# Raw rows gathered ahead for every second edge group, and a node stage's centring moved to VectorE

## The chip, the cores and the metric

One core of a Trainium2 chip runs the whole program in one launch. Its engines each work through a queue of their own, in order, and meet at semaphores: TensorE (PE; PEld is its weight load), VectorE (DVE), ScalarE (ACT), GpSimd (POOL) and SyncE (SP, which here only issues transfers). POOL issues all indirect DMAs (row gathers and scatters by index). The metric is the device time of one launch in microseconds, lower is better.

## The reference, cut to what matters

50000 nodes with 64 features, 50000 edges sorted by destination. Two residual graph layers, each behind a layer norm with ReLU:

```python
h = jnp.maximum(_layernorm(x), 0.0)
# first edge layer; row = src, col = dst
Wh = h @ W + b
Wr, Wc = Wh[row], Wh[col]
sim = sum(Wr * Wc) / max(|Wr| * |Wc|, 1e-8)
base = adj_v * softplus(deg_coeff[0] * deg_v + deg_coeff[1]) * (row != col)
prop_pos = segment_sum((base * relu(sim))[:, None] * Wc, row)
prop_neg = segment_sum((base * -relu(-sim))[:, None] * Wc, row)
x = x + softplus(scale) * (c[0] * prop_pos + c[1] * prop_neg + c[2] * Wh)
...
# second edge layer: an MLP on (x_i, x_j) per edge, summed by destination, then an MLP per node
```

So in the first edge layer every edge reads two rows of Wh, that of its source (any node) and that of its destination (near its neighbours', as the edges are sorted), and adds one row to its source's sum.

## The kernel before

The program runs in stages: a prepare block; first node stage; first edge layer; second node stage (layer norm of the new x); second edge layer; last node stage. The first node stage, the first edge layer and the second node stage share one block, so each engine goes from one to the next as its own waits allow.

**Prepare** loads the edges' indices and weights as rows, turns them into columns on TensorE, and keeps the column indices as integers in `edge_i` (L383). It also makes constants.

**First node stage** (`node_phase0`, L551): 49 blocks of 1024 nodes, 8 rows to a partition, in 8 buffer slots. SP loads x; DVE sums each row (`dve_total`, L499) and scales it to a mean (L504); POOL subtracts it (`pool_centre`, L513); ACT squares, DVE sums the squares, ACT takes the root, DVE the reciprocal; h is made partly by DVE (5 of 8 row slices, L546), partly by ACT (3 slices, L540), as `SPLIT` says. TensorE turns h and multiplies by W; ACT copies the product (Wh), DVE adds x1 = x + mix*Wh (L608), SP stores both tables. Between its centrings POOL gathers raw rows of x by source index into `ahead` (L618): 24 groups x 4 tiles = 96 gathers, at a rate of 1 or 2 per block.

**First edge layer** (`edge_*`, layer 0): 98 groups of G = 4 tiles of 128 edges, in 4 slots. Since edges are sorted by destination, the destination rows lie in a window of the table: SP loads the window, DVE makes a one-hot matrix (`lookup`, L1317), and TensorE selects the rows by multiplication (`find`, L1529). The source rows lie anywhere. POOL gathers them from the table Wh (L1267, one DMA for each tile), except in groups 3, 7, ... 95 (`is_ahead`, s == 3): there the raw rows in `ahead` are normalized, turned and multiplied by W inside the layer (`norm_ahead`, `turn_ahead`, `multiply_ahead`, spread over four steps), and ACT copies the result into `ends` (L1447). In POOL's order the 12 gathers of four groups are spread as 3 a step.

With both rows DVE takes the dot products (`compare`), ACT the norms, DVE weighs (`weigh`, L1368), ACT and DVE split each message into three bf16 parts (ACT `high`, L1474; DVE `leave`, L1381; ACT `mid`, L1478; DVE `low`, L1386), TensorE sums messages of equal source within a group (`sums`, L1577), ACT copies the sums, and POOL scatters them by adding into x1 (L1292, four DMAs a group). A scatter first waits until that of the group before it has landed:

```python
if s:
    pool.wait_ge(t.added[s - 1], 16 * G * (k + 1))
```

Orders are written out by `rounds_of_blocks`: in every step an engine runs its list of parts, each for the group that lies so many steps back. In the edge layer these are, for POOL, gather 0 and scatter -3; for DVE indices 0, leave and low -5, compare -4, match -3, lookup -2, address and weigh -4, norm_ahead -2; for ACT mid -3, norms -2, sums -3, found -1, high -2, turned_ahead -1, norm_ahead 0; for TensorE sums -3, multiply_ahead -1, find 0, turn_ahead -1. DVE's `indices` (L1310) for a group waits until the rows of the group four earlier are there.

Of the kernel before, what the change touches and what calls it, by code (L numbers as in the profile page):

```python
# [34 lines left out]
AHEAD = ESLOTS - 1  # L35
# [4 lines left out]
AHEADS = GROUPS // ESLOTS  # L40
# [73 lines left out]
def build(nc, x, src, dst, edge_weight, edge_weight_n2, W, b, deg_coeff, coeff_param, scale_param,  # L114
          mW1, mb1, mW2, mb2, uW1, ub1, uW2, ub2, out):
    ctx = ExitStack()
    with ctx:
# [44 lines left out]
        prepare(nc, c, tabs, src, dst, edge_weight, edge_weight_n2, W, b, deg_coeff, coeff_param,  # L162
                scale_param, mW1, mb1, mW2, mb2, uW1, ub1, uW2, ub2)
        first_phases(nc, c, tabs, x, sb)
# [7 lines left out]
def prepare(nc, c, tabs, src, dst, edge_weight, edge_weight_n2, W, b, deg_coeff, coeff_param,  # L172
            scale_param, mW1, mb1, mW2, mb2, uW1, ub1, uW2, ub2):

    with ExitStack() as ctx:
# [42 lines left out]
        rel_ready, rel_turned = sem("rel_ready"), sem("rel_turned")  # L218

        with nc.Block() as block:  # L220
            @block.sync
            def _(sp):

                sp.wait_ge(pads_made, 4)
                for i, (rows, arr) in enumerate(((rows_i[:, 0], src), (rows_i[:, 1], dst),
                                                 (rows_f[:, 2], edge_weight),
                                                 (rows_f[:, 3], edge_weight_n2))):
                    whole = FULL * P * P
                    sp.dma_start(rows[:, 0:FULL, :],
                                 arr[0:whole].rearrange("(c q e) -> q c e", q=P, e=P)).then_inc(rows_loaded, 16)  # L230
                    sp.dma_start(rows[0:REST_T, FULL, :],
                                 arr[whole:whole + REST_T * P].rearrange("(q e) -> q e", e=P)).then_inc(rows_loaded, 16)
                    sp.dma_start(rows[REST_T:REST_T + 1, FULL, 0:REST_E],
                                 arr[whole + REST_T * P:E].rearrange("(q e) -> q e", q=1)).then_inc(rows_loaded, 16)

                sp.wait_ge(rows_ready, 1)
# [13 lines left out]
            def _(act):  # L250
# [17 lines left out]
                act.wait_ge(rows_loaded, 12 * 16)  # L268
# [13 lines left out]
            def _(pool):  # L282
# [26 lines left out]
                nc.gpsimd.memset(c["eps_ln"][:], EPS_LN).then_inc(pool_made, 1)  # L309

            @block.tensor
            def _(pe):

                pe.wait_ge(pool_made, 8)
                pe.wait_ge(rows_ready, 1)
                for i in range(4):
                    for ch in range(CHUNKS):
# [24 lines left out]
            def _(dve):  # L342
                steps = Steps(dve, dve_steps)
                dve.wait_ge(rows_loaded, 12 * 16)
                for i in range(2):
                    steps.mark(nc.vector.tensor_copy(rows_f[:, i, 0:FULL, :], rows_i[:, i, 0:FULL, :]))
                steps.mark(nc.vector.tensor_copy(rows_f[0:LAST_T, 0, FULL, :], rows_i[0:LAST_T, 0, FULL, :]))
# [32 lines left out]
                flat = lambda a: a.rearrange("p g j -> p (g j)")  # L380
                for i in range(2):
                    steps.mark(nc.vector.tensor_copy(flat(ef[:, i, 0:GROUPS, :]), c["bank"][i][:, 0:TC]))
                    steps.mark(nc.vector.tensor_copy(flat(c["edge_i"][:, i, 0:GROUPS, :]), c["bank"][i][:, 0:TC]))  # L383
# [38 lines left out]
def rounds_of_blocks(eng, parts, slots=0, blocks=0):  # L422
# [18 lines left out]
    with eng.Fori(first, full) as k:  # L441
        steps(k)
    for k in range(full, full + first + 1):
        steps(k)
# [36 lines left out]
class LayerNorm:  # L481
# [25 lines left out]
    def pool_centre(self, pool, s, k):  # L507
        pool.wait_ge(self.mean_ready, count(s, k))
        if began(k):
            pool.wait_ge(self.h_ready, count(s, k, SLOTS))  # L510
            if self.h_act_ready:
                pool.wait_ge(self.h_act_ready, count(s, k, SLOTS))
        self.nc.gpsimd.tensor_tensor(rows(self.xc[s][:]), rows(self.x[s][:]), by_row(self.mean[s][:]),  # L513
                                     ALU.subtract).then_inc(self.xc_ready, 1)
# [36 lines left out]
def node_phase0(nc, c, tabs, x, slots):  # L551
# [7 lines left out]
    SPLIT = R // 2 + 1  # L559
# [30 lines left out]
    def vector(dve):  # L590
        def mean(s, k):
            ln.dve_total(dve, s, k)
            ln.dve_mean(dve, s, k)
# [17 lines left out]
        rounds_of_blocks(dve, [(-2, squares), (0, mean), (-6, add_x), (-2, normed)])  # L611

    def gpsimd(pool):
        rows_ahead = [(g, j) for g in range(AHEADS) for j in range(G)]

        def gather_ahead(start, end):
            for g, j in rows_ahead[start:end]:
                pool.indirect_dma_start(  # L618
                    out=c["ahead"][:, g, j, :], out_offset=None, in_=x,
                    in_offset=bass.IndirectOffsetOnAxis(ap=c["edge_i"][:, 0, ESLOTS * g + AHEAD, j:j + 1], axis=0),  # L620
                ).then_inc(c["ahead_in"], 16)
# [57 lines left out]
def first_phases(nc, c, tabs, x, sb):  # L679
# [3 lines left out]
    with ExitStack() as early:  # L683
        c["ahead"] = early.enter_context(nc.sbuf_tensor("ahead", [P, AHEADS, G, D], FP32))
# [413 lines left out]
class AheadBuffers:  # L1098


    def __init__(self, c, slots):
        def buf(name, shape):
            return slots.bufs(f"ahead_{name}", shape, 1)[0]
# [3 lines left out]
        self.total, self.mean, self.ssq, self.std, self.rstd = (  # L1107
            buf(n, [P, G]) for n in ("total", "mean", "ssq", "std", "rstd"))
        (self.total_ready, self.mean_ready, self.xc_ready, self.sq_ready, self.ssq_ready, self.std_ready,
         self.rstd_ready, self.h_ready, self.turned, self.hT_ready, self.wh_done, self.copied) = (  # L1110
            slots.sem(f"ahead_{n}") for n in ("total_ready", "mean_ready", "xc_ready", "sq_ready", "ssq_ready", "std_ready",
                                              "rstd_ready", "h_ready", "turned", "hT_ready", "wh_done", "copied"))

    def due(self, s, k, at):

        return s == at and (not isinstance(k, int) or k < AHEADS)

    def row(self, k):
        return self.rows[:, bass.ds(k, 1), :, :].rearrange("p g j d -> p (g j) d")
# [8 lines left out]
class EdgeBuffers:  # L1128
    def __init__(self, c, slots, layer, early=False):
        def bufs(name, shape, dt=FP32):  # L1130
            return slots.bufs(name, shape, ESLOTS, dt)

        self.src_at = layer
# [67 lines left out]
    def is_ahead(self, s, near):  # L1201

        return near and self.layer == 0 and s == AHEAD

    def all_gathered(self, eng, s, k, near):

        if self.is_ahead(s, near):
            eng.wait_ge(self.ahead.copied, k + 1)
            return
        eng.wait_ge(self.gathered[s], 16 * G * (1 if near else 2) * (k + 1))  # L1210
# [7 lines left out]
def edge_loads(nc, sp, c, tabs, t, layer, near):  # L1218
# [33 lines left out]
    rounds_of_blocks(sp, [(0, load)] + [(0, clear)] * clears, ESLOTS, GROUPS)  # L1252
# [4 lines left out]
def edge_pool(nc, pool, c, tabs, t, layer, near):  # L1257
# [14 lines left out]
    def gather(s, k):  # L1272
        if layer == 0 and near:
            last = isinstance(k, int) and k * ESLOTS + s == GROUPS - 1
# [21 lines left out]
    rounds_of_blocks(pool, [(0, gather), (-3, scatter)], ESLOTS, GROUPS)  # L1296
# [4 lines left out]
def edge_vector(nc, dve, c, t, layer, near):  # L1301
# [98 lines left out]
    def norm_ahead(s, k):  # L1400
        a = t.ahead
        if a.due(s, k, 0):
            if not began(k):
                dve.wait_ge(c["ahead_in"], 16 * AHEADS * G)
            nc.vector.tensor_reduce(a.total[:], a.row(k), AX.X, ALU.add).then_inc(a.total_ready, 1)
            dve.wait_ge(a.total_ready, k + 1)
            nc.vector.tensor_scalar(a.mean[:], a.total[:], 1.0 / D, None, ALU.mult).then_inc(a.mean_ready, 1)
            dve.wait_ge(a.mean_ready, k + 1)
            nc.vector.tensor_tensor(a.split(a.xc), a.row(k), a.by_row(a.mean), ALU.subtract).then_inc(a.xc_ready, 1)
        if a.due(s, k, 1):  # L1410
            dve.wait_ge(a.sq_ready, k + 1)
            nc.vector.tensor_reduce(a.ssq[:], a.split(a.sq), AX.X, ALU.add).then_inc(a.ssq_ready, 1)
# [370 lines left out]
```

## Time and profile before

| | us |
|---|---|
| median of 3 runs | 2255.3 (2253.9 to 2256.5) |
| profiled execution, its own time | 2259.9 |
| its span in the trace | 2258.1 |
| busy: PE / DVE / ACT / POOL | 1571.7 / 1505.1 / 820.1 / 1608.8 |
| scatters in the first edge layer, POOL (L1292) | 629.3, 392 of 1605 ns |
| gathers in the first edge layer, POOL (L1267) | 289.5, 296 of 978 ns |
| raw gathers in the first node stage, POOL (L618) | 94.1, 96 of 980 ns |

The profile is of one execution; times in it are counted from the start of its span. Busy is the time in which an engine executed an instruction (of a DMA issued by POOL, the time of issuing it, not that of the transfer). An engine's idle time is put down to what released it; "issue" means that it waited for nothing that the profile shows.

### The profile page before, as it was taken

What the parts mean: (1) busy time and instruction counts of PE and PEld (TensorE: products, weight loads), DVE (VectorE), ACT (ScalarE), POOL (GpSimd) and SP (SyncE); (2) the same over time, 40 slices, a digit from 0 to 9 for tenths busy, and PEclk for the clock granted to TensorE, in tenths of its full rate; (3) what the DMA queues carried; (4) which work ended last, traced back from release to release, by engine and by line L of the source; (5) the groups of instructions that cost most, each with busy time, mean ns of one, the idle gap of its engine ahead of it and who ended that gap; (6) DMA issues with size and microseconds to landing.
All of it is one profiled execution on the core that took longest, in us unless ns stands there. A gap on an engine that the chain in (4) does not pass through costs nothing. (4 is left out here: it accounts for less than half of the span.)

```text
span 2258.1 us, 53146 instructions
## 1 busy us (share of the span) xinstructions
PE 1571.7 (70%) x13771; PEld 1298.6 (58%) x13771; DVE 1505.1 (67%) x5885; ACT 820.1 (36%) x3189; POOL 1608.8 (71%) x1364
## 2 busy tenths in 40 slices
PE   3774866666666666666666640049999999989998
PEld 2553766665666666665666640037788888863333
DVE  5885766666666666666666646948888888873333
ACT  3775323232233223232233223723333333334443
POOL 4887688888888888888888878557777777732222
PEclk9888555555555555555555555569999999999999
DMA  3776644444444454444454524765555555516665
GB/s 96 251 241 213 143 91 87 92 86 84 85 91 88 89 90 88 91 87 85 82 96 84 89 20 139 257 172 122 126 125 122 127 126 122 125 41 177 178 177 152
DMA packets 355230, 273.14 MB, mean 121 GB/s; under 512 B 94720, under 2 KB 298704, under 8 KB 355152
## 3 DMA queue, kind: packets, MB, share of 16 engines
q1 hardware_dynamic: 271530, 233.22, 35.6%
q0 software_dynamic: 81536, 38.61, 15.9%
q8 instruction: 29, 0.48, 0.1%
q10 hardware_dynamic: 2086, 0.43, 0.1%
q14 instruction: 49, 0.40, 0.1%
HBM read 206.75 MB, written 65.34 MB: 120 GB/s over the span
## 5 line engine op out<-in xcount | busy, mean ns | idle before, releaser
L1292 POOL DMA_INDIRECT x<-e_sums,e_to x392 | 629.3, 1605 | 141.3 <-issue 116.0
L1529 PE MATMUL bank<-e_window,e_onehot 128*128 128x64 f32 x2352 | 526.9, 423 | 171.8 <-DVE e_onehot L1317 153.8
L1529 PEld LDWEIGHTS bank<-e_window,e_onehot 128*128 128x128 f32 x2352 | 509.0, 331 | 190.2 <-issue 127.4
L936 POOL DMA_INDIRECT e_near_source<-h,e_near_ids x392 | 395.7, 1009 | 130.5 <-issue 105.4
L1267 POOL DMA_INDIRECT e_ends<-wh,e_ids x296 | 289.5, 978 | 91.8 <-issue 88.7
L1577 PE MATMUL bank<-e_parts,e_same 128*128 128x64 bf16 x2940 | 173.7, 241 | 220.1 <-DVE e_parts L1386 220.1
L1577 PEld LDWEIGHTS bank<-e_parts,e_same 128*128 128x128 bf16 x2940 | 165.5, 131 | 236.6 <-issue 236.6
L1046 PE MATMUL bank<-e_near_to_edge,e_near_window 128*64 128x128 f32 x2352 | 149.8, 278 | 151.1 <-DMA e_near_window<-h 151.1
L1046 PEld LDWEIGHTS bank<-e_near_to_edge,e_near_window 128*64 128x64 f32 x2352 | 133.5, 140 | 152.5 <-issue 152.2
L1310 DVE COPY e_ids<-edge_i 128x8 int32 (+1 forms) x98 | 17.8, 184 | 297.3 <-DMA e_ends<-wh,e_ids 296.6
L1334 DVE SCALAR_TENSOR_TENSOR e_same<-e_owners,e_ef,bank 128x512 bf16<-128x512 f32 (+3 forms) x392 | 191.5, 545 | 7.1 <-DVE e_ef L1325 4.4
L1671 POOL TENSOR_TENSOR n_x<-n_x,ub_row 128x512 f32<-128x512 f32 x49 | 62.0, 1266 | 183.8 <-DMA n_x<-x 183.8
L1019 ACT ACTIVATE e_near_hid<-bank,mb_col 128x512 f32<-128x512 f32 x98 | 67.4, 687 | 331.4 <-PE bank L1066 306.9
L1317 DVE TENSOR_SCALAR e_onehot<-e_rel,in_window 128x512 f32<-128x512 f16 x294 | 135.8, 518 | 13.1 <-DMA e_rel<-rel 13.1
L995 DVE TENSOR_TENSOR agg_sb<-bank,agg_sb 128x194 f32 x392 | 137.7, 351 | 1.7 <-PE bank L1089 0.6
L957 DVE TENSOR_SCALAR e_near_to_edge<-e_near_rel,in_window 128x512 f32<-128x512 f16 x294 | 125.8, 483 | 5.1 <-DMA e_near_rel<-rel 4.9
L1474 ACT CAST e_parts<-bank 128x256 bf16<-128x256 f32 x98 | 36.5, 372 | 250.6 <-DVE bank L1368 250.6
L618 POOL DMA_INDIRECT ahead<-in_x_dram,edge_i x96 | 94.1, 980 | 45.7 <-POOLq L220 24.1
L1478 ACT CAST e_parts<-bank 128x256 bf16<-128x256 f32 x98 | 36.5, 373 | 244.5 <-DVE bank L1381 244.4
L1089 PE MATMUL bank<-e_near_to_node,e_near_parts 128*64 128x194 bf16 x2352 | 117.9, 249 | 3.3 <-DVE e_near_parts L979 3.3
L1089 PEld LDWEIGHTS bank<-e_near_to_node,e_near_parts 128*64 128x64 bf16 x2352 | 96.6, 110 | 35.6 <-DVE agg_sb L995 16.3
L964 DVE TENSOR_SCALAR e_near_to_node<-in_span,rel_col 128x388 bf16<-128x388 f16 x392 | 113.8, 333 | 0.0
(175 smaller groups left out, 3225.6 us busy)
## 6 DMA issues: line engine op xcount, KB each, us to landing
e_window<-wh SPq DMA_DIRECT2D x392, 96.0 KB
e_near_window<-h SPq DMA_DIRECT2D x392, 96.0 KB
e_owners<-ends SPq DMA_DIRECT2D x98, 256.0 KB, 3.0
n_x<-x SPq DMA_DIRECT2D x98, 256.0 KB, 3.1
n_x<-in_x_dram SPq DMA_DIRECT2D x49, 256.0 KB, 2.9
wh<-n_wh SPq DMA_DIRECT2D x49, 256.0 KB, 2.1
x<-n_x SPq DMA_DIRECT2D x49, 256.0 KB, 2.6
e_rel<-rel SPq DMA_DIRECT2D x98, 128.0 KB, 3.3
```

What stands on the lines that cost most here:

```text
L936: pool.indirect_dma_start(out=t.source[s][:, j, :], out_offset=None, in_=tabs["h1"], in_offset=bass.IndirectOffsetOnAxis(ap=t.ids[s][:, j: ...
L957: nc.vector.tensor_scalar(t.to_edge[s % 2][:, w, :], t.rel[s][:], c["in_window"][:, w:w + 1], None, ALU.is_equal).then_inc(t.to_edge_ready, 1)
L964: nc.vector.tensor_scalar(t.to_node[s % 2][:, j], c["in_span"][:], c["rel_col"][:, bass.ds(ESLOTS * k + s, 1), j:j + 1].rearrange("p a j - ...
L995: nc.vector.tensor_tensor(here, sums, here, ALU.add).then_inc(t.agg_ready, 1)
L1046: last = nc.tensor.matmul(bank[s % 2][half:half + D, j * P:(j + 1) * P], t.window[s][:, j, w, :], t.to_edge[s % 2][:, w, j * P:(j + 1) * P ...
L1089: last = nc.tensor.matmul(to[odd * D:(odd + 1) * D, j % 2 * HALF:(j % 2 + 1) * HALF], t.parts[s % 2][:, part, j, :], t.to_node[s % 2][:, j ...
L1267: pool.indirect_dma_start(out=t.ends[s][:, j, at, :], out_offset=None, in_=gathered_tab, in_offset=bass.IndirectOffsetOnAxis(ap=t.ids[s][: ...
L1292: pool.indirect_dma_start(out=added_tab, out_offset=bass.IndirectOffsetOnAxis(ap=t.to[s][:, j:j + 1], axis=0), in_=t.sums[s][:, j, :], in_ ...
L1317: last = nc.vector.tensor_scalar(t.onehot[s][:, w, :], t.rel[s][:], c["in_window"][:, w:w + 1], None, ALU.is_equal)
L1334: nc.vector.scalar_tensor_tensor(t.same[s][:, same_block(j, j):same_block(j, G - 1) + 1, :].rearrange("p b i -> p (b i)"), t.owners[s][:, ...
L1529: last = nc.tensor.matmul(bank[FIND_BANKS[s]][:, j * D:(j + 1) * D], onehot, window, start=w == 0, stop=w == WK - 1)
L1577: last = nc.tensor.matmul(bank[6 + s % 2][:, i * D:(i + 1) * D], t.same[s][:, same_block(j, i), :], t.parts[s][:, part, j, :], start=j == ...
```

## The change

- The groups whose source rows come from raw x are now 3, 5, 7, ... 95: 47 instead of 24, so 188 raw gathers instead of 96, and 204 gathers from Wh in the edge layer instead of 296. In POOL's order they are 2 a step (group 1, which is odd but not ahead, has its four in a step, and so has group 97).
- The first 14 raw gathers are issued in the prepare block, as soon as the source indices are columns; for that the source ids are loaded, turned and cast ahead of the others. The remaining 174 stand without a break in the first node stage.
- In the first node stage the centring leaves POOL. DVE does it as total * (-1/64) + x, in one operation, and the mean is no longer made. h is split 4 slices to 4 (5 to 3 before).
- In the edge layer the normalization of an ahead group is the same in form, without a mean, with two sets of its small buffers, and begins anew every second step instead of every fourth.
- One round more is written out at the end of the edge layer's loops (`plain`).

```diff
-AHEAD = ESLOTS - 1
+AHEAD_FIRST, AHEAD_EVERY = 3, 2
...
+EARLY = 14
+AHEADS = (GROUPS - 1 - AHEAD_FIRST) // AHEAD_EVERY
...
+def gather_ahead(pool, c, x, start, end):
+    for n in range(start, end):
+        pool.indirect_dma_start(
+            out=c["ahead"][:, n // G, n % G, :], out_offset=None, in_=x,
+            in_offset=bass.IndirectOffsetOnAxis(
+                ap=c["edge_i"][:, 0, AHEAD_FIRST + AHEAD_EVERY * (n // G), n % G:n % G + 1], axis=0),
+        ).then_inc(c["ahead_in"], 16)
...
+                pool.wait_ge(src_taken, 1)
+                gather_ahead(pool, c, x, 0, EARLY)
...
+                dve.wait_ge(src_loaded, 3 * 16)
+                nc.vector.tensor_copy(rows_f[:, 0, 0:FULL, :], rows_i[:, 0, 0:FULL, :]).then_inc(src_ready, 1)
...
+                dve.wait_ge(cols_done, 1)
+                nc.vector.tensor_copy(flat(c["edge_i"][:, 0, 0:GROUPS, :]), c["bank"][0][:, 0:TC]).then_inc(src_taken, 1)
...
-    def pool_centre(self, pool, s, k):
-        pool.wait_ge(self.mean_ready, count(s, k))
+    def dve_centre(self, dve, s, k):
+        dve.wait_ge(self.total_ready, count(s, k))
...
-        self.nc.gpsimd.tensor_tensor(rows(self.xc[s][:]), rows(self.x[s][:]), by_row(self.mean[s][:]),
-                                     ALU.subtract).then_inc(self.xc_ready, 1)
+        self.nc.vector.scalar_tensor_tensor(rows(self.xc[s][:]), by_row(self.total[s][:]), -1.0 / D, rows(self.x[s][:]),
+                                            ALU.mult, ALU.add).then_inc(self.xc_ready, 1)
...
-    SPLIT = R // 2 + 1
+    SPLIT = R // 2
...
-        rounds_of_blocks(dve, [(-2, squares), (0, mean), (-6, add_x), (-2, normed)])
+        rounds_of_blocks(dve, [(-2, squares), (0, total), (-6, add_x), (0, centre), (-2, normed)])
...
-        gather_ahead(0, 6)
-        for n in range(BLOCKS):
-            ln.pool_centre(pool, n % SLOTS, n // SLOTS)
-            gather_ahead(6 + 8 * n // 5, 6 + 8 * (n + 1) // 5)
-        gather_ahead(6 + 8 * BLOCKS // 5, len(rows_ahead))
+        gather_ahead(pool, c, x, EARLY, AHEADS * G)
...
-        return s == at and (not isinstance(k, int) or k < AHEADS)
+        return (s - at) % 2 == 0 and (not isinstance(k, int) or 0 <= self.nth(s, k, at) < AHEADS)
...
-            share = AHEAD * G // ESLOTS
-            for n in range(share * s, G * (s + 1) if last else share * (s + 1)):
-                gather_rows(n // G, k, n % G)
+            for n in range(2 * s, 2 * s + 2):
+                gather_rows(AHEAD_EVERY * (n // G), k, n % G)
+            if s % AHEAD_EVERY and not t.is_ahead(s, k, near):
+                for j in range(G):
+                    gather_rows(s, k, j)
...
-            if not began(k):
+            if isinstance(n, int) and n == 0:
                 dve.wait_ge(c["ahead_in"], 16 * AHEADS * G)
```

## Rows read from the trace of the kernel before

**Rows 1.** Windows of two stages: length; busy us by engine; clock, DMA share, GB/s.
```profile
29.30:217.90 188.60, 119.52 (x637) 86.26 (x637) 141.62 (x346) 124.40 (x344) 155.23 (x145) 0.87 0.68 224
...
217.90:1370.00 1152.10, 740.73 (x5460) 698.33 (x5460) 721.54 (x3571) 339.35 (x2056) 918.84 (x688) 0.50 0.48 87
```

**Rows 2.** POOL's groups, first edge layer: busy us, mean ns | idle before.
```profile
L1292 POOL DMA_INDIRECT x<-e_sums,e_to x392 | 629.3, 1605 | 141.3 <-issue 116.0 <-DVE e_to L1398 12.8 <-DMA x<-e_sums,e_to 8.3
...
L1267 POOL DMA_INDIRECT e_ends<-wh,e_ids x296 | 289.5, 978 | 91.8 <-issue 88.7 <-DMA x<-e_sums,e_to 3.0
```

**Rows 3.** Waits from 300 to 1300 us: who waited for whom, total, times, longest.
```profile
DVE e_ids L1310 <- DMA e_ends<-wh,e_ids: 286.9, 65, 5.0
```

**Rows 4.** POOL in the first node stage: ns min/median/max, first and last start.
```profile
L618 POOL DMA_INDIRECT ahead<-in_x_dram,edge_i x96: 943/967/1373, 29.3 to 215.2; - x96
...
L513 POOL TENSOR_TENSOR n_xc<-n_x,n_mean x49: 1045/1067/1586, 36.7 to 196.7; 128x512 f32<-128x512 f32 x49
```

**Rows 5.** Timeline of POOL, entry to edge layer: start, duration, operation, [idle before].
```profile
217.92 0.94 POOL L1267 DMA_INDIRECT e_ends<-wh,e_ids  x1 [1.81 <-issue]
```

**Rows 6.** Timeline of the prepare block, DVE's first copy.
```profile
8.35 0.63 DVE L346 CAST rows_f<-rows_i 128x384 f32<-128x384 int32 x2 [8.24 <-DMA rows_f<-in_edge_weight_n_dram]
```

**Rows 7.** DVE's add of x1; ScalarE's slices of h (60 to 210 us).
```profile
L608 DVE SCALAR_TENSOR_TENSOR n_x<-n_wh,mix,n_x x49: 739/751/1612, 52.5 to 209.5; 128x512 f32<-128x512 f32 x49
...
L540 ACT ACTIVATE n_h<-n_xc,n_rstd 128x64 f32<-128x64 f32 x129 | 35.6, 345 | 0.0
```

**Rows 8.** Timeline of POOL in the middle of the edge layer.
```profile
706.34 0.95 POOL L1267 DMA_INDIRECT e_ends<-wh,e_ids  x1 [0.30 <-issue]
...
719.15 1.62 POOL L1292 DMA_INDIRECT x<-e_sums,e_to  x1 [0.39 <-issue]
```

**Rows 9.** The same stretch on TensorE, ScalarE and DVE.
```profile
701.85 5.39 PE L1529 MATMUL bank<-e_window,e_onehot 128*128 128x64 f32 x24 [2.20 <-DVE e_onehot L1317]
...
707.70 0.37 ACT L1499 COPY e_ahead_hT<-bank 128x256 f32<-128x256 f32 x1 [3.27 <-PE bank L1589]
...
708.92 0.26 DVE L1310 COPY e_ids<-edge_i 128x8 int32 x1 [4.90 <-DMA e_ends<-wh,e_ids]
...
709.95 0.42 DVE L1386 SCALAR_TENSOR_TENSOR e_parts<-bank,e_parts 128x256 bf16<-128x256 f32 x1 [0.44 <-ACT e_parts L1478]
...
716.46 0.41 DVE L1405 TENSOR_REDUCE e_ahead_total<-ahead 128x4 f32 x1
...
717.45 0.16 DVE L1310 COPY e_ids<-edge_i 128x8 int32 x1
...
718.39 0.42 DVE L1386 SCALAR_TENSOR_TENSOR e_parts<-bank,e_parts 128x256 bf16<-128x256 f32 x1 [0.44 <-issue]
...
723.01 3.24 PE L1529 MATMUL bank<-e_window,e_onehot 128*128 128x64 f32 x14 [1.53 <-DVE e_onehot L1317]
```

**Rows 10.** Timeline of the first 20 us of the edge layer.
```profile
225.34 0.41 DVE L1405 TENSOR_REDUCE e_ahead_total<-ahead 128x4 f32<-128x256 f32 x1
...
233.29 0.22 DVE L1350 SCALAR_TENSOR_TENSOR e_prod<-e_ends,bank 128x64 f32<-128x64 f32 x1 [2.69 <-ACT e_sq L1435]
...
245.62 1.64 POOL L1292 DMA_INDIRECT x<-e_sums,e_to  x1 [12.80 <-DVE e_to L1398]
```

**Rows 11.** Timeline of POOL, last scatters, no gathers between.
```profile
1337.53 1.56 POOL L1292 DMA_INDIRECT x<-e_sums,e_to  x1 [0.31 <-issue]
...
1341.57 1.56 POOL L1292 DMA_INDIRECT x<-e_sums,e_to  x1 [2.48 <-DMA x<-e_sums,e_to]
```

**Rows 12.** Landing of two last scatters (321.08, 1208.82), then all after 1320 us.
```profile
DMA to landing us min/median/max: 3.5/3.5/3.5
...
DMA to landing us min/median/max: 4.2/4.2/4.2
...
DMA to landing us min/median/max: 3.1/3.2/3.5
```

More of the change, by code:

```diff
@@ L440, in rounds_of_blocks @@
         steps(k)
-    with eng.Fori(first, full) as k:
+    with eng.Fori(first, full - plain) as k:
         steps(k)
-    for k in range(full, full + first + 1):
+    for k in range(full - plain, full + first + 1):
         steps(k)
@@ L590, in vector, with total, centre @@
     def vector(dve):
-        def mean(s, k):
+        def total(s, k):
             ln.dve_total(dve, s, k)
-            ln.dve_mean(dve, s, k)
+        def centre(s, k):
+            ln.dve_centre(dve, s, k)
         def squares(s, k):
@@ L676, in node_phase0, with first_phases @@
     return sync, vector, gpsimd, scalar, tensor
-def first_phases(nc, c, tabs, x, sb):
+def first_phases(nc, c, tabs, x, sb, early):
     before, done = c["sems"], Semaphores(nc)
     c["done"] = done
-    with ExitStack() as early:
-        c["ahead"] = early.enter_context(nc.sbuf_tensor("ahead", [P, AHEADS, G, D], FP32))
+    with early:
         c["sems"] = done
@@ L1102, in buf, with nth, own, row @@
         def buf(name, shape):
[L1103 removed]
+            return slots.bufs(f"ahead_{name}", shape, 2)
         self.rows = c["ahead"]
         self.xc, self.sq, self.h, self.hT = (buf(n, [P, G * D]) for n in ("xc", "sq", "h", "hT"))
[L1107 to L1109 removed]
+        self.total, self.ssq, self.std, self.rstd = (
+            buf(n, [P, G]) for n in ("total", "ssq", "std", "rstd"))
+        (self.total_ready, self.xc_ready, self.sq_ready, self.ssq_ready, self.std_ready,
          self.rstd_ready, self.h_ready, self.turned, self.hT_ready, self.wh_done, self.copied) = (
[L1111 removed]
+            slots.sem(f"ahead_{n}") for n in ("total_ready", "xc_ready", "sq_ready", "ssq_ready", "std_ready",
                                               "rstd_ready", "h_ready", "turned", "hT_ready", "wh_done", "copied"))
     def due(self, s, k, at):
[L1116 to L1119 removed]
+        return (s - at) % 2 == 0 and (not isinstance(k, int) or 0 <= self.nth(s, k, at) < AHEADS)
+    def nth(self, s, k, at):
+        return ESLOTS // 2 * k + (s - at) // 2
+    def own(self, s, at, a):
+        return a[(s - at) // 2 % 2]
+    def row(self, s, k, at):
+        return self.rows[:, bass.ds(self.nth(s, k, at), 1), :, :].rearrange("p g j d -> p (g j) d")
     def split(self, a):
@@ L1131, in bufs @@
             return slots.bufs(name, shape, ESLOTS, dt)
+        self.plain = 1 - layer
         self.src_at = layer
@@ L1199, in end_rows, with is_ahead @@
         return self.ends[s][:, j, end, :]
-    def is_ahead(self, s, near):
-        return near and self.layer == 0 and s == AHEAD
+    def is_ahead(self, s, k, near):
+        among = not isinstance(k, int) or 0 <= ESLOTS * k + s - AHEAD_FIRST < AHEAD_EVERY * AHEADS
+        return near and self.layer == 0 and s % AHEAD_EVERY == AHEAD_FIRST % AHEAD_EVERY and among
     def all_gathered(self, eng, s, k, near):
-        if self.is_ahead(s, near):
-            eng.wait_ge(self.ahead.copied, k + 1)
+        if self.is_ahead(s, k, near):
+            eng.wait_ge(self.ahead.copied, self.ahead.nth(s, k, AHEAD_FIRST) + 1)
             return
-        eng.wait_ge(self.gathered[s], 16 * G * (1 if near else 2) * (k + 1))
+        times = 1 if near and self.layer == 0 and s % AHEAD_EVERY else k + 1
+        if near and self.layer == 0 and s % AHEAD_EVERY and k:
+            times = 2
+        eng.wait_ge(self.gathered[s], 16 * G * (1 if near else 2) * times)
 def same_block(j, i):
@@ L1294, in scatter @@
                 in_=t.sums[s][:, j, :], in_offset=None, compute_op=ALU.add).then_inc(t.added[s], 16)
-    rounds_of_blocks(pool, [(0, gather), (-3, scatter)], ESLOTS, GROUPS)
+    rounds_of_blocks(pool, [(0, gather), (-3, scatter)], ESLOTS, GROUPS, t.plain)
     for s in range(ESLOTS):
@@ L1444, in found @@
             act.wait_ge(t.ends_used, count(s, k, ESLOTS, ESLOTS))
-        if t.is_ahead(s, near):
-            act.wait_ge(t.ahead.wh_done, k + 1)
+        if t.is_ahead(s, k, near):
+            act.wait_ge(t.ahead.wh_done, t.ahead.nth(s, k, AHEAD_FIRST) + 1)
             nc.scalar.copy(t.ends[s][:, :, t.src_at, :],
@@ L1497, in turned_ahead @@
         if a.due(s, k, 2):
-            act.wait_ge(a.turned, k + 1)
-            nc.scalar.copy(a.hT[:], bank[AHEAD_BANK][:, 0:G * D]).then_inc(a.hT_ready, 1)
+            act.wait_ge(a.turned, a.nth(s, k, 2) + 1)
+            nc.scalar.copy(a.own(s, 2, a.hT)[:], bank[AHEAD_BANK][:, 0:G * D]).then_inc(a.hT_ready, 1)
     if layer == 0:
@@ L1584, in turn_ahead @@
         if a.due(s, k, 2):
-            pe.wait_ge(a.h_ready, k + 1)
-            if began(k):
-                pe.wait_ge(a.copied, k)
+            n = a.nth(s, k, 2)
+            pe.wait_ge(a.h_ready, n + 1)
+            if not isinstance(n, int) or n > 0:
+                pe.wait_ge(a.copied, n)
             for q in range(G // 2):
-                last = nc.tensor.transpose(bank[AHEAD_BANK][:, q * P:(q + 1) * P], a.h[:, q * P:(q + 1) * P], c["ident"][:])
+                last = nc.tensor.transpose(bank[AHEAD_BANK][:, q * P:(q + 1) * P],
+                                           a.own(s, 2, a.h)[:, q * P:(q + 1) * P], c["ident"][:])
             last.then_inc(a.turned, 1)
```

97 lines of the change are left out of this document (48 added, 49 removed).

## The prediction

> **What bounds the kernel now.** I read the busy time by stage first. The reader is to see two stages: the first node stage, 188.6 us, in which POOL, DVE and ACT are all busy for about two thirds or more, and the first edge layer, 1152 us, half of the whole span, in which POOL alone is near full (918.8 us busy) [rows 1]. Next the instruction groups of POOL in the edge layer: 392 scatters of 1.605 us and 296 row gathers of 0.978 us, with an issue gap of some 0.30 us ahead of nearly every one [rows 2]. (1.605+0.30)x4 + (0.978+0.30)x3.02 = 11.5 us for a group of four tiles; times 98 that is 1125 us, so the layer is POOL's queue and little else. The waits say the same from the other side: over 1000 us of the layer DVE waited 286.9 us for gathered rows to land [rows 3]. So an indirect DMA taken out of POOL's queue in this layer is worth its 1.28 us, until something else takes over.
>
> In the node stage 96 raw gathers run from 29.3 to 215.2 us and 49 centrings (median 1.07, up to 1.59 us) stand between them [rows 4]. That these gathers end just where the edge layer's first one starts, 217.92 [rows 5], is no accident to be kept: more of them will end later.
>
> **The change part by part.**
>
> *Prepare.* Fourteen raw gathers move here. The loads of all index rows have landed when DVE starts at 8.35 [rows 6]; source ids come first now, so POOL has them no later than about 11 us, and 14 x 1.27 = 18 us end by 29, where POOL stood waiting until 29.3 [rows 4]. Costed at nothing: POOL's idle time until then hides it. Without that cover it would be 18 us. DVE only changes the order of the same copies, with one wait for TensorE between; between -1 and +2 us, I take 0.
>
> *Node stage, POOL.* The 49 centrings leave, and 174 raw gathers remain (47 groups x 4, less 14). Back to back they cost 0.967+0.30 = 1.27 us: 29.3 + 174x1.27 = 250.3, and with the 1.8 us that POOL took to enter the edge layer, less one gap [rows 4, 5], its first gather there stands at 251.8, against 217.92: **+33.9 us**. By the 0.94 us of an unhindered one [rows 5] it is 5 us less.
>
> *Node stage, the rest.* It is hidden behind those gathers. The add of x1 starts from 52.5 to 209.5 us, 49 times: 3.27 us a block [rows 7]. DVE gets the centring, an operation of 512 elements from two SBUF operands like that add, so 0.75 us, and loses the mean and a slice of h; ACT gets one more slice of h, 0.345 us [rows 7]. A block then takes between 3.27 and, if all of the 0.75 is exposed, 4.02 us; the last add stands at 245.5 at the latest (52.5 + 48x4.02), still ahead of the last raw gather. Cost 0; if a block took more than 4.1 us, each 0.1 us beyond would cost 5.
>
> *Start of the edge layer.* DVE's third step now waits for all 188 raw gathers. The last starts at 29.3 + 173x1.27 = 249.0. From an edge gather's start at 706.34 to DVE's release at 708.92 is 2.58 us [rows 8, 9], so DVE goes on at 251.6. Before, from that point (225.34) to the first scatter (245.62) took 20.3 us, of which 2.7 were a wait for squares [rows 10] that will have been computed long before, as windows and one-hots no longer wait for anything. First scatter at 251.6 + 17.6 = 269.2 instead of 245.6: **+23.6 us** (this contains the 33.9).
>
> *Edge layer.* Twelve gathers precede the first scatter in both kernels (before: three in each of four steps; after: two in each, and four of group 1, which is no ahead group). Behind it 284 become 192: 92 x 1.28 = **-117.8 us**.
>
> *What is late next.* A group's scatter waits on POOL until the last scatter of the group before it has landed. Now three gathers lie between and cover it; two remain. Without any, start to start takes 1341.57 - 1337.53 = 4.04 us [rows 11] with landings of 3.2 [rows 12]: landing plus 0.84. With two gathers the queue arrives after 1.56+0.30+2x1.28 = 4.42 us, so a landing over 3.58 us stalls. Of 44 last scatters between 321 and 1301 us whose landing the trace holds, 20 took 3.2 to 3.5, four 3.6, six 3.7, eight 3.8, four 3.9 and two 4.2 (the first and a slowest one are in rows 12). The excess sums to 5.1 us, 0.115 a group: x 97 = **+11 us**. Bounds: 0, and 0.5 a group (+48) if all landings were as slow as the slowest.
>
> *DVE, ACT and TensorE in the edge layer* have 47 ahead groups to normalize rather than 24. That is no matter of busy time but of a chain through two steps, and it comes out close to POOL's pace. In an odd step ACT waits, in its order, for the turned rows, which TensorE makes only behind that step's find; ACT's `mid`, for which DVE's `low` waits, stands behind it. Lengths [rows 9]: low (709.95) to the next ids (717.45) 7.50, of which 0.99 is ahead work (from 716.46); after, an even step has 0.8 for total and centring (no mean) and some 0.6 for reciprocal and h (estimate from the 0.42 of `low`, of the same size): 7.9. Ids to low 0.94, low to the next find 4.62 (718.39 to 723.01). From the find (701.85) to the end of hT's copy (708.07) 6.22, then std and mid, about 0.65 (estimate from the 0.37 of that copy). 7.9+0.94+4.62+6.87 = 20.3 us for two groups. POOL needs 2 x (4x1.905 + 1.98x1.28) = 20.3. A tie: POOL sets the pace, with nothing to spare. I cost it at 0; every microsecond more in the chain costs 49.
>
> Everything behind the layer moves as a whole.
>
> Sum: +23.6 - 117.8 + 11 = -83 us. The profiled execution took 2259.9 us (span 2258.1), 0.2% above the median of 2255.3; 2176.7 by its own time, **2172 us** by the median.
>
> **A rule against it.** Two-operand work moves to DVE while POOL issues without pause. The add of x1 is already such work, 49 times, and the raw gathers beside it had a median of 0.967 and a maximum of 1.373 us, against 0.94 with DVE idle [rows 4, 5]: they lose hundredths. The Trainium skill (SBUF — State Buffer, section "SBUF: two separate sides") has VectorE work with two SBUF inputs and GpSimd work that reads SBUF lock each other out for a whole instruction. By that rule each of the 49 centrings could hold up POOL for its 0.75 us, 37 us in all; by the rows nothing. The maximum of 1.61 us of the add [rows 7], beside a median of 0.75, fits the lock with POOL's centring on the other side, which goes.
>
> **Rivals.**
> 1. *The chain through turn, mid and low binds* instead of POOL: for, the tie above; against, scatters have 4 to 5 us of slack behind their sums (low at 709.95, their scatter not before 719.15 [rows 8, 9]). At 21.3 us a pair it gives 2161+49 = 2210. At 22.1 the gain is gone, and beyond that this ends **slower**; 22.6 gives 2161 + 49x2.3 = 2274.
> 2. *The landing wait is longer* than now, as transfers crowd: 0.5 us a group, 2161+48 = 2209.
> 3. *VectorE's centring blocks POOL's issues*: 2172+37 = 2209.
> 4. *The node stage becomes the bound* because raw gathers crowd its loads, so that the change does not hide there: a block of 4.6 us ends at 273 and the first scatter comes 21 us later, 2193. For, the stage already moved 224 GB/s [rows 1]; against, 78 more gathers of 32 KB add some 13 GB/s over it.
>
> **How the numbers follow.** A difference below 0.2% (4.5 us) can't be told from none here. Forecast 62% (its own range, 2155 to 2190, by the gather at 1.24, no stall, or a stall of 0.3); rival 1 13%, of which 5 on the slow side and 2 at no change; rival 2 13%; rival 3 4%; rival 4 6%; 2% for a slower prepare or a colder start without a name, counted slower. Range 2152 to 2214: it takes in rivals 2, 3 and 4 and the near half of 1. Faster 0.91, same 0.02, slower 0.07.
>
> **What would show it.** No POOL arithmetic in the node stage, raw gathers back to back from about 29 to 250, DVE's last add between 215 and 245, then DVE idle until about 251. First edge scatter near 269, scatters of successive groups 10.2 to 10.4 us apart, last one near 1283. On POOL, waits ahead of the first scatter of a group by "DMA x<-e_sums" of about 0.1 us on average; if these are 0.5, rival 2. If scatters wait for sums or `e_to`, and `mid` for DVE's `low`, rival 1. Raw gathers of 1.2 us and more: rival 3. I am wrong in the sign only if a pair of groups takes over 22 us.

## The result, and the profile after

The changed kernel takes **2216.97 us** (median of 8 runs, 2211.75 to 2219.96) against 2255.04 us for the kernel before on the same chip: a ratio of 0.9829 [0.9817, 0.9840], 38 us less. Forecast were 2172 us and a range of 2152 to 2214. The sign was right, the size was not: 38 of the 83 us came, and the time lies above the range.

The profiled execution after took 2216.7 us by its own time (span 2214.9), where that of before took 2259.9. POOL's groups in the page of the changed kernel (line, operation, count | busy us, mean ns | idle before):

```profile
L1315 POOL DMA_INDIRECT x<-e_sums,e_to x392 | 629.9, 1607 | 168.5 <-issue 127.4
...
L1289 POOL DMA_INDIRECT e_ends<-wh,e_ids x204 | 203.9, 1000 | 62.1 <-issue 60.3
...
L177 POOL DMA_INDIRECT ahead<-in_x_dram,edge_i x188 | 190.2, 1012 | 66.4 <-issue 60.9
```

Against [rows 2] the edge layer lost its 92 gathers (85.6 us busy and 29.7 us idle). The 392 scatters cost the same, but the idle time ahead of them rose from 141.3 to 168.5 us, although the kernel before spent 12.8 of its 141.3 on the start of the layer and this one only 5.0.

Where the start of the layer stands, by the timelines of POOL and then of DVE at the end of the first node stage:

```profile
28.48 0.94 POOL L177 DMA_INDIRECT ahead<-in_x_dram,edge_i  x1 [3.07 <-POOLq L233]
...
260.82 0.94 POOL L177 DMA_INDIRECT ahead<-in_x_dram,edge_i  x1 [0.30 <-issue]
262.06 0.94 POOL L1289 DMA_INDIRECT e_ends<-wh,e_ids  x1 [0.30 <-issue]
...
282.16 1.95 POOL L1315 DMA_INDIRECT x<-e_sums,e_to  x1 [5.00 <-issue]
...
1324.60 1.56 POOL L1315 DMA_INDIRECT x<-e_sums,e_to  x1 [0.30 <-issue]
```

```profile
230.03 0.75 DVE L631 SCALAR_TENSOR_TENSOR n_x<-n_wh,mix,n_x 128x512 f32<-128x512 f32 x1 [1.46 <-ACT n_wh L651]
...
263.32 0.42 DVE L1429 TENSOR_REDUCE e_ahead_total<-ahead 128x4 f32<-128x256 f32 x1 [19.46 <-DMA ahead<-in_x_dram,edge_i]
```

The node stage's last add stands at 230.03, and DVE then waits 19.46 us for the raw rows: that stage is hidden, as forecast, but behind gathers that end later than forecast. The layer's first scatter comes at 282.16 (before: 245.62 [rows 10]; forecast: 269.2), its last at 1324.60. From the first to the last are 1042.4 us, where the forecast has 1014.

| stretch | forecast | measured | miss |
|---|---|---|---|
| start of the last raw gather | 249.0 | 260.8 | +11.8 |
| from there to the first scatter | 20.2 | 21.3 | +1.2 |
| first to last scatter | 1014 | 1042.4 | +28.4 |

The sum is 41.4 us. The rest of the kernel moved as a whole: the last scatter stands 41.9 us earlier than before (1366.48 there), the end of the span 43.2.

**The 28 us** are nearly all in the waits of POOL. Between 320 and 1280 us, waits of the changed kernel (who waited for whom: total us, times, longest):

```profile
POOL x L1315 <- issue: 114.0, 322, 1.6
POOL x L1315 <- DMA x<-e_sums,e_to: 27.5, 20, 2.0
POOL x L1315 <- DVE e_ids L1333: 5.5, 18, 0.3
```

The kernel before has a single wait of 0.8 us for landings in that stretch. The list understates it now, since a wait of up to 1.6 us stands as "issue" too. So I took each group's idle time ahead of its first scatter from POOL's timeline, for the 93 groups that stand behind two gathers, and averaged by the step of the loop (a group's number modulo four): 0.49, 1.09, 0.40 and 0.84 us in steps 0 to 3, where the issue gap alone is 0.30 (before: 0.30, 0.40, 0.33, 0.30). That is 0.41 us a group above the gap, 38 us in all; 11 were forecast. Every second group is the bad one. Two successive groups in POOL's timeline:

```profile
705.36 1.55 POOL L1315 DMA_INDIRECT x<-e_sums,e_to  x1 [0.30 <-issue]
707.21 1.02 POOL L1289 DMA_INDIRECT e_ends<-wh,e_ids  x1 [0.30 <-issue]
708.53 0.96 POOL L1289 DMA_INDIRECT e_ends<-wh,e_ids  x1 [0.30 <-issue]
709.80 1.62 POOL L1315 DMA_INDIRECT x<-e_sums,e_to  x1 [0.30 <-issue]
...
715.48 1.64 POOL L1315 DMA_INDIRECT x<-e_sums,e_to  x1 [0.30 <-issue]
717.43 1.01 POOL L1289 DMA_INDIRECT e_ends<-wh,e_ids  x1 [0.30 <-issue]
718.75 0.97 POOL L1289 DMA_INDIRECT e_ends<-wh,e_ids  x1 [0.30 <-issue]
721.59 1.62 POOL L1315 DMA_INDIRECT x<-e_sums,e_to  x1 [1.87 <-DMA x<-e_sums,e_to]
```

and SP's queue in the same stretch, which loads a later group's numbers (L1251, 256 KB; L1255, 128 KB) and windows (L1262, four of 96 KB):

```profile
703.35 0.33 SPq L1251 DMA_DIRECT2D e_owners<-ends  x1
703.86 0.33 SPq L1255 DMA_DIRECT2D e_rel<-rel  x1
705.03 3.83 SPq L1262 DMA_DIRECT2D e_window<-wh  x4
715.41 0.33 SPq L1251 DMA_DIRECT2D e_owners<-ends  x1
715.91 0.33 SPq L1255 DMA_DIRECT2D e_rel<-rel  x1
717.08 3.83 SPq L1262 DMA_DIRECT2D e_window<-wh  x4
```

Where the number loads started 2.0 us ahead of the group's last scatter (703.35, 705.36), nothing is late. Where they start with it (715.41, 715.48), the next group's scatter stands 6.11 us behind it: a landing of about 5.3 us by the 0.84 of [rows 11, 12], where 3.2 to 4.2 were expected. The whole layer looks the same: of the 93 last scatters, 41 have the start of the number loads between 1 us ahead of them and 0.4 us behind, and 30 of the 38 us stand behind these. This gave the theory that the experiments test: the landing is late because SP's loads start together with the scatter.

**The 12 us** are in the raw gathers. Groups by form, 60 to 210 us, of the changed kernel:

```profile
L177 POOL DMA_INDIRECT ahead<-in_x_dram,edge_i x110 | 113.8, 1035 | 37.7 <-issue 37.7
...
L631 DVE SCALAR_TENSOR_TENSOR n_x<-n_wh,mix,n_x 128x512 f32<-128x512 f32 x39 | 29.0, 744 | 0.0
L534 DVE SCALAR_TENSOR_TENSOR n_xc<-n_total,n_x 128x512 f32<-128x512 f32 x39 | 26.7, 686 | 0.0
```

A gather takes 1.035 us instead of 0.967. The gap of 0.34 by the mean is 0.30 everywhere but for one idle stretch, ahead of the 114th gather of the stage:

```profile
183.52 0.94 POOL L177 DMA_INDIRECT ahead<-in_x_dram,edge_i  x1 [4.48 <-issue]
```

It stands ahead of that same gather in every other kernel here with these 47 groups, with 3.3 to 4.8 us; what POOL does in it, no trace shows. So of the 12 us some 8 are longer gathers, and some 4 are this stretch. The timelines of DVE and of POOL show which gathers pay:

```profile
142.31 0.69 DVE L534 SCALAR_TENSOR_TENSOR n_xc<-n_total,n_x 128x512 f32<-128x512 f32 x1
...
149.74 0.74 DVE L631 SCALAR_TENSOR_TENSOR n_x<-n_wh,mix,n_x 128x512 f32<-128x512 f32 x1
150.40 0.69 DVE L534 SCALAR_TENSOR_TENSOR n_xc<-n_total,n_x 128x512 f32<-128x512 f32 x1
```

```profile
142.51 1.31 POOL L177 DMA_INDIRECT ahead<-in_x_dram,edge_i  x1 [0.30 <-issue]
144.12 0.94 POOL L177 DMA_INDIRECT ahead<-in_x_dram,edge_i  x1 [0.30 <-issue]
...
149.33 0.94 POOL L177 DMA_INDIRECT ahead<-in_x_dram,edge_i  x1 [0.30 <-issue]
150.58 1.32 POOL L177 DMA_INDIRECT ahead<-in_x_dram,edge_i  x1 [0.31 <-issue]
```

The gather at 142.51 starts under the centring (which ends at 143.00) and ends at 143.82; that at 150.58 does the same (151.09, 151.90). Both end 0.81 to 0.82 us after DVE's operation. The gather at 149.33 was already under way when the add began (149.74) and takes its 0.94. Of the 174 gathers of the stage, 47 start under an add or a centring, and 44 of these end 0.81 to 0.83 us after it.

### The profile page after: what moved, and what is told of

The parts are those of the page before. It is cut to its first block and busy times, and to the rows that moved or that the text cites. A ratio compares the mean times of both kernels' runs of the same rounds, so it can differ in the third digit from the quotient of the medians.

```text
span 2214.9 us, 53659 instructions
## 1 busy us (share of the span) xinstructions
PE 1647.4 (74%) x13932; PEld 1353.0 (61%) x13932; DVE 1543.2 (70%) x5976; ACT 860.6 (39%) x3330; POOL 1558.0 (70%) x1315
## 5 line engine op out<-in xcount | busy, mean ns | idle before, releaser
L1315 POOL DMA_INDIRECT x<-e_sums,e_to x392 | 629.9, 1607 | 168.5 <-issue 127.4
L1289 POOL DMA_INDIRECT e_ends<-wh,e_ids x204 | 203.9, 1000 | 62.1 <-issue 60.3
L177 POOL DMA_INDIRECT ahead<-in_x_dram,edge_i x188 | 190.2, 1012 | 66.4 <-issue 60.9
L1340 DVE TENSOR_SCALAR e_onehot<-e_rel,in_window 128x512 f32<-128x512 f16 x294 | 130.3, 500 | 10.4 <-DMA e_rel<-rel 10.4
L1499 ACT CAST e_parts<-bank 128x256 bf16<-128x256 f32 x98 | 36.5, 372 | 215.0 <-DVE bank L1391 215.0
L1744 DVE COPY n_outT<-bank 128x512 f32<-128x512 f32 x49 | 33.9, 692 | 116.7 <-PE bank L1773 116.7
```

Of the source, the lines that this page charges most:

```text
L177: pool.indirect_dma_start(out=c["ahead"][:, n // G, n % G, :], out_offset=None, in_=x, in_offset=bass.IndirectOffsetOnAxis(ap=c["edge_i"][ ...
L1289: pool.indirect_dma_start(out=t.ends[s][:, j, at, :], out_offset=None, in_=gathered_tab, in_offset=bass.IndirectOffsetOnAxis(ap=t.ids[s][: ...
L1315: pool.indirect_dma_start(out=added_tab, out_offset=bass.IndirectOffsetOnAxis(ap=t.to[s][:, j:j + 1], axis=0), in_=t.sums[s][:, j, :], in_ ...
L1340: last = nc.vector.tensor_scalar(t.onehot[s][:, w, :], t.rel[s][:], c["in_window"][:, w:w + 1], None, ALU.is_equal)
```

## The experiments

All were timed in 5 rounds, against runs of the kernel before on the same chip: 2252.0 us for the first four kernels, 2253.3 for the next four, 2252.7 for the last.

**1. SP's loads wait until the scatter has landed.** One wait ahead of a group's loads, for the landing of the scatters of the group seven before it, which keeps the loads from starting together with them. It takes no wait away.

```diff
     def load(s, k):
+        if layer == 0 and near and has(s, k, 7, ESLOTS):
+            sp.wait_ge(t.added[(s + 1) % ESLOTS], 16 * G * (k if s == ESLOTS - 1 else k - 1))
```

> Changed kernel; SP's loads for group g (numbers, then windows) first wait until the scatter of group g-7 has landed, the one that POOL is issuing when these loads start now. Theory A (a group's last scatter lands late because SP starts some 768 KB of loads at the same moment, and two gathers no longer cover that): the waits ahead of a group's first scatter fall from 0.41 us above the usual gap to about 0.1, 25 to 30 us less, some 2190 us. Rival B (the landing is slow at this pace whatever SP does, or the scatter waits for its sums): no change, 2217 within 5. Rival C (the loads only move and then delay the gathers' landing): part of the gain or none, and DVE's wait for gathered rows grows.

Measured: 2175.0 us (2172.3 to 2176.6), ratio 0.9655 [0.9642, 0.9668]. That is 39 us below the changed kernel, by the ratios (0.9829 - 0.9655 = 0.0174). Its timeline of POOL, and of SP's queue:

```profile
699.85 1.56 POOL L1317 DMA_INDIRECT x<-e_sums,e_to  x1 [0.30 <-issue]
701.72 1.02 POOL L1291 DMA_INDIRECT e_ends<-wh,e_ids  x1 [0.30 <-issue]
703.04 0.97 POOL L1291 DMA_INDIRECT e_ends<-wh,e_ids  x1 [0.30 <-issue]
704.32 1.62 POOL L1317 DMA_INDIRECT x<-e_sums,e_to  x1 [0.30 <-issue]
```

```profile
703.29 0.33 SPq L1253 DMA_DIRECT2D e_owners<-ends  x1
```

The loads now start 3.4 us behind the last scatter, and the next scatter is ready when POOL reaches it. Over the layer the idle time above the gap fell from 0.41 to 0.01 us a group (37 of the 38 us). Scatters became a little cheaper to issue and gathers dearer:

```profile
L1317 POOL DMA_INDIRECT x<-e_sums,e_to x392 | 621.1, 1584 | 131.0 <-issue 123.0 <-DMA x<-e_sums,e_to 7.4 <-DVE e_to L1423 0.3
...
L1291 POOL DMA_INDIRECT e_ends<-wh,e_ids x204 | 209.1, 1025 | 62.1 <-issue 45.4 <-DMA x<-e_sums,e_to 11.6 <-DVE e_to L1423 4.9
```

So the loads, where they start with the scatter, cause the wait, and nearly the whole of it; more came back than I had expected.

**2. The row totals in PSUM.** The first node stage's totals go to columns of a PSUM bank, so that the centring has one operand in SBUF rather than two. The add keeps its two.

```diff
-    def __init__(self, nc, c, slots, h):
+    def __init__(self, nc, c, slots, h, total_in_psum=False):
...
+        if total_in_psum:
+            self.total = [c["bank"][RSTD_BANK][:, (SLOTS + i) * R:(SLOTS + i + 1) * R] for i in range(SLOTS)]
...
-    ln = LayerNorm(nc, c, slots, [rows(a[:]) for a in h])
+    ln = LayerNorm(nc, c, slots, [rows(a[:]) for a in h], True)
```

> Changed kernel; the row totals of the first node stage lie in PSUM, so that DVE's centring has one SBUF operand instead of two. Theory A (an operation of DVE with two SBUF operands holds up POOL's issue of a raw gather that starts under it; the centring is one of two such per block): raw gathers between 60 and 210 us fall from 1.035 us to about 0.98, the first edge gather comes 5 to 9 us earlier, 2209 to 2212 us. Rival B (raw gathers are slower beside DVE for another reason): gathers and time as they are, 2217 within 3.

Measured: 2209.7 us, ratio 0.9806 [0.9792, 0.9820], which can't be told from the changed kernel's. DVE's timeline, then POOL's:

```profile
208.57 0.69 DVE L536 SCALAR_TENSOR_TENSOR n_xc<-bank,n_x 128x512 f32<-128x512 f32 x1
```

```profile
208.77 0.94 POOL L177 DMA_INDIRECT ahead<-in_x_dram,edge_i  x1 [0.30 <-issue]
```

This gather starts 0.20 us into the centring, as that at 142.51 did in the changed kernel, but takes its 0.94 us and not 1.31. All 10 gathers that start under a centring here take 0.94 us; in the changed kernel 15 did so and took 1.29 by the median. The add, which keeps its two SBUF operands, still holds a gather: all 38 that start under it end 0.81 to 0.82 us after it. So it is the two SBUF operands, not DVE at work. The gain is small, since the add comes right ahead of the centring and catches gathers anyhow (38 of them here, 47 under either operation in the changed kernel): the first edge gather moved from 262.06 to 260.29 only, against the 5 to 9 us I expected. The direction is right, the size missed, and the time itself settles nothing.

**3. The centring back on POOL**, with the mean and the 5:3 split; the raw gathers stay as many.

```diff
-        rounds_of_blocks(dve, [(-2, squares), (0, total), (-6, add_x), (0, centre), (-2, normed)])
+        rounds_of_blocks(dve, [(-2, squares), (0, total), (-6, add_x), (-2, normed)])
...
-    SPLIT = R // 2
+    SPLIT = R // 2 + 1
...
+        for n in range(BLOCKS):
+            ln.pool_centre(pool, n % SLOTS, n // SLOTS)
+            gather_ahead(pool, c, x, EARLY + 6 + (rest - 6) * n // BLOCKS, EARLY + 6 + (rest - 6) * (n + 1) // BLOCKS)
```

> Changed kernel; only the centring goes back to POOL, between the raw gathers, with the mean on DVE and the h split of before (5 to 3). Theory A (POOL's queue is the clock from prepare to the end of the edge layer): 49 centrings of 1.07 to 1.3 us and their gaps, 55 to 70 us more, less some 10 for gathers no longer held up: 2265 to 2285 us, slower than before the change. Rival B (the node stage is set by DVE and ACT or by the loads): less than 15 us more.

Measured: 2273.0 us, ratio 1.0085 [1.0071, 1.0098]. The first edge gather stands at 313.01, 51 us later than in the changed kernel, the last scatter at 1383.42, 59 later. POOL's queue sets the pace of the node stage, but not its very end: the last raw gather starts at 300.31, and POOL then stands idle until the last blocks, centred late, are written:

```profile
313.01 0.94 POOL L1291 DMA_INDIRECT e_ends<-wh,e_ids  x1 [11.77 <-issue]
```

The gathers ahead alone, without the centring's move, would have lost.

**4. No raw gather in the prepare block.**

```diff
-EARLY = 14
+EARLY = 0
```

> Changed kernel; no raw gather in the prepare block, all 188 in the node stage. Theory A (the 14 early ones are wholly hidden): 14 x 1.25 to 1.35 = 17 to 19 us more, about 2235 us. Rival B (they delay the prepare block or are hidden anyway behind the node stage): 2217 within 5.

Measured: 2231.9 us (four runs), ratio 0.9909 [0.9893, 0.9924], 18 us above the changed kernel by the ratios (0.0080 of 2255). The first edge gather moved from 262.06 to 278.23. Those 14 gathers are hidden where they are.

**5. The changed kernel again**, unedited, on the chip of the next three.

> The changed kernel as it is, on the chip on which the three others of this set run, so that they are compared with it there: 0.983 of the kernel before by every theory.

Measured: 2212.2 us, ratio 0.9822 [0.9809, 0.9835]: as the first time.

**6. The wait of experiment 1 in the kernel before.** The same two lines in its `load`.

> Kernel before, with SP's loads behind the landing of the scatter of group g-7, and nothing else. Theory A (the loads make that landing slow in the kernel before too, but three gathers cover it): the waits saved are 3 us in all and scatters issue some 0.02 us faster, 3 to 12 us less, against some 40 in the changed kernel. Rival B (delaying the loads is worth as much there, for a reason that has nothing to do with the cover): 30 us less or more.

Measured: 2255.0 us, ratio 1.0013 [1.0002, 1.0024]. Worth nothing there, where I had expected 3 to 12 us. Of the late landings only some 3 us in all reached POOL before, since a third gather stood in the gap. That the landings themselves became shorter, this trace shows directly: with the loads 3 us and more behind the scatter they take 3.17 us by the median (67 on record), where the kernel before has 3.50 in step 2 and 3.77 in step 3, with the loads 2.9 and 1.4 us ahead of the scatter. The gain of experiment 1 is therefore no general one that any kernel of this form would have had: it exists only once that cover is gone.

**7. The centring's move alone**, in the kernel before: centring on DVE, split 4:4, its 96 raw gathers without a break.

```diff
-    SPLIT = R // 2 + 1
+    SPLIT = R // 2
...
-        rounds_of_blocks(dve, [(-2, squares), (0, mean), (-6, add_x), (-2, normed)])
+        rounds_of_blocks(dve, [(-2, squares), (0, total), (-6, add_x), (0, centre), (-2, normed)])
...
-        gather_ahead(0, 6)
-        for n in range(BLOCKS):
-            ln.pool_centre(pool, n % SLOTS, n // SLOTS)
-            gather_ahead(6 + 8 * n // 5, 6 + 8 * (n + 1) // 5)
-        gather_ahead(6 + 8 * BLOCKS // 5, len(rows_ahead))
+        gather_ahead(0, len(rows_ahead))
```

> Kernel before, with the centring on DVE and h split 4 to 4 in the first node stage and its 96 raw gathers issued back to back; edge layer and prepare block as before. Theory A (POOL's freed time is worth something only where it is filled with gathers of the layer): POOL ends its raw gathers near 155 us and then waits for the node stage, whose block takes 3.6 to 3.9 us instead of 3.3: the layer starts 15 to 22 us later, 2265 to 2277 us, slower. Rival B (the centring on POOL held up the node stage): 2230 to 2250 us.

Measured: 2272.9 us, ratio 1.0082 [1.0068, 1.0096]. Now DVE's queue sets the node stage's end (of the 150 us from 60 to 210 it is busy for 121.0 and waits 27.4 for ScalarE's root): its last add moved from 209.5 to 232.8, and POOL, done with the raw rows at 157, stands still until the table is written:

```profile
238.83 0.94 POOL L1264 DMA_INDIRECT e_ends<-wh,e_ids  x1 [81.30 <-issue]
```

Each half of the change loses about 0.8% (experiments 3 and 7); together they gain 1.7%.

**8. Loads behind the landing, totals in PSUM, and 16 raw gathers in the prepare block**: experiments 1 and 2 in one kernel, and `EARLY = 16`.

> Changed kernel with loads behind the landing, totals in PSUM and 16 early gathers instead of 14. Theory A (the gains add on POOL's queue): 39 for the loads, 2 to 5 for the totals, 2.5 for two more gathers in the prepare block's idle time: 2167 to 2172 us where the kernel before takes 2252. Rival B (with the landing wait gone the chain of turn, mid and low or the fill of the layer binds): no better than with the loads alone, 2175.

Measured: 2169.0 us, ratio 0.9623 [0.9610, 0.9636], the fastest of all; it beats both kernels. Its interval lies just below that of experiment 1.

**9. Only the windows wait for the landing.** The same two lines, moved in `load` behind the two number loads, ahead of the four window loads.

> Changed kernel; only the four window loads of group g (384 KB) wait for the landing of group g-7's scatter, the two loads of numbers ahead of them (384 KB) do not. Theory A1 (the windows, whose rows reach the queues together with the last scatter's, make its landing late): as with all loads behind, some 2175 us where the kernel before takes 2252. Theory A2 (the numbers, which start first and are spread to all partitions, do it): most of the wait stays, 2200 us or more.

Measured: 2207.1 us, ratio 0.9794 [0.9776, 0.9812]: 6 to 8 us below the changed kernel by its two ratios, 31 above experiment 1. POOL's timeline, then SP's:

```profile
713.03 1.65 POOL L1317 DMA_INDIRECT x<-e_sums,e_to  x1 [0.31 <-issue]
...
718.82 1.62 POOL L1317 DMA_INDIRECT x<-e_sums,e_to  x1 [1.55 <-DMA x<-e_sums,e_to]
```

```profile
712.96 0.33 SPq L1251 DMA_DIRECT2D e_owners<-ends  x1
...
718.79 3.82 SPq L1264 DMA_DIRECT2D e_window<-wh  x4
```

The last scatter before, at 713.03, by its own record:

```profile
DMA to landing us min/median/max: 4.9/4.9/4.9
```

With the windows out of the way until 718.79, the scatter still lands late when the two number loads start with it. This trace holds the landings of all groups' last scatters, so that they need not be worked out: 4.22 us by the median, up to 5.15, where the number loads start between 0.3 us ahead of the scatter and 0.4 us behind it (39 groups), and 3.24 where they start 1.0 to 2.2 us ahead (41 groups). So the number loads alone, 384 KB that go to all 128 partitions, keep most of the wait, and the windows are worth the 6 to 8 us at most. Which of the two, and by what queueing, was not taken apart and stays open.

## Why the prediction was wrong, by its own steps

- *What is late next* is **the step that failed**: 11 us costed, 38 measured. The mechanism was right (two gathers cover 3.58 us of landing, what exceeds it stalls), and rival 2 named it with 0.5 us a group; the measured 0.41 lies near that. What failed is the sample: I took the 44 landings that the trace of the kernel before holds for those of every group in the changed kernel. All 44 are of steps 2 and 3 of the loop. Of step 0, whose last scatter starts together with SP's loads, none was on record (nor of step 1), and 19 of the 38 us stand behind step 0. A row that I had in hand said so: the scatter at 719.15 [rows 8] waited 0.39 instead of 0.30, behind *three* gathers. The scatter before it had started at 713.28, with SP's loads at 713.20 (below): a gap of 5.87 us, far over the 4.42 that two gathers cover, and a landing of some 5.0 us (less 0.84), not 4.2. But a full sample would not have shown all of it either, as the change moves the loads: step 2's last scatter started 2.85 us behind them before (median) and landed in 3.50, in the changed kernel it starts with them (0.02 us), and 12 us stand behind it. Experiment 1 took the cause away and 37 of the 38 us came back. Two smaller slips: 93 groups stand behind two gathers, not 97, and with every landing as slow as the slowest, 4.2, the upper bound would be 0.62 us a group and not 0.5.

```profile
713.28 1.64 POOL L1292 DMA_INDIRECT x<-e_sums,e_to  x1 [0.30 <-issue]
```

```profile
713.20 0.33 SPq L1229 DMA_DIRECT2D e_owners<-ends  x1
```

- *Node stage, POOL*: 1.27 us a raw gather costed, 1.343 measured ((260.82 - 28.48) / 173), 12.6 us in all, less 0.8 for an earlier start. Some 4 of them are the idle stretch of 4.48 us at 183.52, which no row announced and whose cause stays open; some 8 are longer gathers. I set the lock against "by the rows nothing", from a median of 0.967 [rows 4]. But the maximum of 1.373 in that row was the sign: of the 96 gathers 9 started under an add, and 6 of these took 1.10 to 1.37 us. In the kernel before a third of POOL's work there was centrings, and gathers met one two-operand operation of DVE a block; now they meet two, back to back. The Trainium skill (SBUF — State Buffer, section "SBUF: two separate sides") has a VectorE operation with two SBUF inputs and a GpSimd operation that reads SBUF exclude each other for the whole of the one that started first. The traces agree with it: a gather that starts under such an operation waits for its end, one with a PSUM operand doesn't hold it (experiment 2), and the add's slowest case fell from 1.612 us [rows 7] to 0.772 when POOL's centring went. The other way round these gathers hold nothing up: adds that began while one was under way took 0.74 to 0.75 us. Only the price that I drew from it, a whole 0.75 us for each of 49 centrings, was too high: a gather pays only what is left of the operation when it starts, less than 0.4 us in the two that are shown (1.31 and 1.32 against 0.94), and 47 of the 98 operations caught one. Of rival 3's 37 us 8 are left, the adds' part included.
- *Start of the edge layer*: 1.2 us late beyond that; DVE went on 2.50 us after the last raw gather's start, as worked out (2.58).
- *Edge layer, 92 gathers less*: right. Experiment 1, without the waits, has 1001 us between first and last scatter (283.92 to 1285.36), and 1120.9 - 117.8 = 1003.
- *Prepare* at nothing: right; the 14 gathers start at 7.62, and POOL is released at 28.48 (before 29.3). Experiment 4 gives the price without that cover, 18 us, as stated.
- *Node stage, the rest*: right. The last add at 230.03 lies in the 215 to 245 that were named, and DVE's 19.46 us of idle time prove the cover. Experiment 7 shows the cost without it: the first edge gather 20.9 us later (238.83 against 217.92), the time 19.6 us longer. Rival 4 is out.
- *DVE, ACT and TensorE's chain*: the tie was no bound. DVE waited 187.1 us for gathered rows between 320 and 1300 us (before 286.9 from 300 to 1300 [rows 3]), and in experiment 1 still 124.6 at 10.2 us a group. Rival 1 is out, with that margin.

## What to carry to other kernels

A transfer's landing time is a distribution only if all its places are in the sample: where a loop has a pattern of several steps, look at each step, and ask which other transfers start in the same moment, now and after the change. Before taking work out of a queue, look for the waits that it now covers; one that already shows (0.39 instead of 0.30) has no cover left to give. When such a wait turns up, try to move the transfers that start together with the late one: two lines on an engine that was never busy gave as much again as the whole change, and nothing without it.

## What the runs showed of the hardware

- Loads of 256 and 128 KB that write the same numbers to all 128 partitions put off the landing of an accumulating scatter that starts with them: 4.22 us by the median and up to 5.15, against 3.24 where they start 1.0 to 2.2 us ahead (experiment 9) and 3.17 where they and the windows start 3 us and more behind (experiment 6). With the windows close behind, the one scatter worked out above took about 5.3 us. Moving all these loads behind the landing cost little where it gained nothing: a ratio of 1.0013 [1.0002, 1.0024] (experiment 6).
- An indirect gather that starts under a VectorE operation with two SBUF operands ends 0.81 to 0.83 us after that operation's end in 44 of 47 cases, where 0.94 is its whole free duration; one that is already under way loses nothing, and one that starts under a centring with an operand in PSUM loses nothing either (10 of 10, experiment 2).
